# Membrane potential and gate scratch in a PSUM bank, 16 tokens moved between two convolution groups

### What is the reference?

```python
# layer 0: recurrent
h_next = tanh(x_t @ Wx.T + h @ Wh.T)          # the layer gives the h before the step
# layer 1: spiking
ut = a * (ut - st) + (1.0 - a) * (wx_t + st @ Vz)
st = (ut - 1.0 > 0)
# layer 2: mixture of experts, 2 shared (silu gated) and 8 routed (gelu), top 2
s = sigmoid(router_in @ W_router.T)
_, topk_idx = top_k(s + router_bias, 2)
gates = where(denom > 1e-9, s_sel / (denom + 1e-9), 0.5)
out = (shared_out / 2 + sum_e gelu(x @ r_w1[e].T) @ r_w2[e].T * gates_full[:, e]) / 4
# layer 3: causal convolution with 32 taps, projections, linear scan
conv = conv_b + sum(x_pad[:, k:k + L, :] * conv_w[k, 0] for k in range(32))
state = decay * state + dt * softplus(conv @ Wp_b) * (x @ Ws)
y = tanh(conv @ Wp_c) * state ; x = x + y @ Wo + bo
```

### What does the change do?

The taps of group 1 cover 240 tokens and not 256, and those of group 2 cover 144 and not 128. That leaves the sums of a group at most 2 x 240 columns of `dve_bank`, and 32 columns are free. In these lie now four buffers of 8 columns: `u_own` (the membrane in the slots where VectorE does the decay), `scores`, `chosen0` and `gate_a`. Where ScalarE does the decay, the membrane goes to `u_mem` in SBUF as before. The factor of the gates is formed by a tensor_scalar with `denom_ok` as a scalar per partition, in place of a scalar_tensor_tensor.

```diff
+MOVED = {2: 16}
+SUM_COLS = 2 * P - MOVED[2]
...
-        scores, select = sb("scores", [P, N_ROUTED]), sb("select", [P, N_ROUTED])
+        select = sb("select", [P, N_ROUTED])
...
-        chosen0, chosen, picked = sb("chosen0", [P, N_ROUTED]), sb("chosen", [P, N_ROUTED]), sb("picked", [P, N_ROUTED])
+        chosen, picked = sb("chosen", [P, N_ROUTED]), sb("picked", [P, N_ROUTED])
...
-        gate_a = sb("gate_a", [P, N_ROUTED])
...
-        conv_sums = [dve_bank[:, kd * 2 * P:(kd + 1) * 2 * P] for kd in range(KD)]
+        conv_sums = [dve_bank[:, kd * SUM_COLS:(kd + 1) * SUM_COLS] for kd in range(KD)]
+        beside = lambda j: dve_bank[:, KD * SUM_COLS + j * N_ROUTED:KD * SUM_COLS + (j + 1) * N_ROUTED]
+        u_own = beside(0).rearrange("p (k n) -> p k n", k=KD)
+        scores, chosen0, gate_a = [beside(1 + j) for j in range(3)]
...
-        group = lambda q: slice(chunk(GROUPS[q][0]).start, chunk(GROUPS[q][1] - 1).stop)
+        group = lambda q: slice(chunk(GROUPS[q][0]).start - MOVED.get(q, 0), chunk(GROUPS[q][1] - 1).stop - MOVED.get(q + 1, 0))
...
-                    ins = nc.vector.scalar_tensor_tensor(gate_scale[own], denom_inv[own], unit, denom_ok[own], ALU.mult, ALU.mult)
+                    ins = nc.vector.tensor_scalar(gate_scale[own], denom_inv[own], unit, denom_ok[own, 0:1], ALU.mult, ALU.mult)
...
-                    nc.vector.tensor_tensor(u_mem[:], sums, minus_kept[s % 2][:], ALU.subtract).then_inc(membrane, 1)
+                    nc.vector.tensor_tensor(u_own if s < T - 1 and kept_by_dve(s) else u_mem[:], sums, minus_kept[s % 2][:], ALU.subtract).then_inc(membrane, 1)
...
-                    nc.vector.tensor_tensor(minus_kept[(s + 1) % 2][:], u_mem[:], minus_a[:], ALU.mult).then_inc(kept_dve, 1)
+                    nc.vector.tensor_tensor(minus_kept[(s + 1) % 2][:], u_own, minus_a[:], ALU.mult).then_inc(kept_dve, 1)
```

### What did one profiled run look like?

The page is one execution under the profiler, slowest core; times in us unless marked ns, Lnnn a source line. Parts: engine busy times, 40 slices in busy tenths (PEclk is TensorE's granted clock), DMA queues, the critical chain, the costliest instruction groups (busy, mean ns, idle before and its releaser), DMA issues.

```text
span 377.7 us, 22400 instructions; the slowest of 8 cores (371.4 to 377.7 us)
## 1 busy us (share of the span) xinstructions
PE 344.7 (91%) x8902; PEld 330.7 (88%) x8902; DVE 292.3 (77%) x1662; ACT 258.9 (69%) x1227; POOL 215.6 (57%) x411
## 2 busy tenths in 40 slices
PE   2779987999899999999999899999999998959894
PEld 2667877999899999999999899899899997959784
DVE  3767796768456799875567699989788989998885
ACT  4545676767567677776667787887777876874904
POOL 2566555912651266438743496579545766894762
PEclk9999999999999999999999999999999999998996
DMA  7995401002000100010002000010001001000003
GB/s 192 304 309 145 160 8 29 5 3 46 19 4 4 60 3 3 8 59 5 3 3 59 6 4 4 5 59 4 3 5 59 6 4 31 30 31 3 3 2 112
DMA packets 6872, 17.07 MB, mean 45 GB/s; under 512 B 1776, under 2 KB 3056, under 8 KB 6768
## 3 DMA queue, kind: packets, MB, share of 16 engines
q1 hardware_dynamic: 6688, 15.64, 14.0%
q10 hardware_dynamic: 80, 0.00, 0.0%
HBM read 14.55 MB, written 1.08 MB: 41 GB/s over the span
## 4 chain that ended last, share of the span: by engine, by line
PE 67%; DVE 18%; issue 5%; ACT 4%; DMA 3%; POOL 1%; DVEq 0%; POOLq 0%; ACTq 0%
PE rnn_bank L564 21%; PE hid_bank L564 19%; PE spike_bank L564 14%; PE y_bank L564 13%; DVE dve_bank L998 4%; DVE hid_lo L1110 2%; DVE u_mem L1035 2%; DMA gates_all<-gates_scratch 1%; DVE minus_kept L1049 1%; DMA small<-small_w 1%; DVE h_split L1044 1%; POOL hid L1229 1%; DVE spikes L1038 1%; ACT h_split L801 1%; DVE rows L1008 1%
## 5 line engine op out<-in xcount | busy, mean ns | idle before, releaser
L564 PE MATMUL rnn_bank<-h_split,wh_split 128*128 128x40 f16 (+3 forms) x3060 | 130.3, 182 | 11.7 <-ACT h_split L801 5.4
L564 PEld LDWEIGHTS rnn_bank<-h_split,wh_split 128*128 128x128 f16 x3060 | 109.6, 98 | 20.5 <-DVE h_split L1044 8.0
L564 PE MATMUL hid_bank<-stream_split,w_split 128*128 128x128 f16 (+1 forms) x1728 | 119.5, 214 | 4.0 <-DVE act_g L1090 4.0
L564 PEld LDWEIGHTS hid_bank<-stream_split,w_split 128*128 128x128 f16 x1728 | 92.7, 98 | 4.2 <-DVE act_g L1090 4.1
L564 PE MATMUL spike_bank<-spikes,v_split 128*128 128x40 f16 (+3 forms) x2040 | 92.1, 180 | 2.9 <-issue 2.0
L801 ACT ACTIVATE h_split<-rnn_bank 128x8 f16<-128x8 f32 x255 | 45.0, 176 | 70.8 <-PE rnn_bank L564 68.8
L564 PE MATMUL y_bank<-hid_hi,w_split 128*128 128x128 f16 (+1 forms) x864 | 90.4, 214 | 1.2 <-DVE hid_lo L1110 0.8
L1035 DVE TENSOR_TENSOR u_mem<-spike_bank,minus_kept 128x8 f32<-128x8 f32 x256 | 41.7, 163 | 64.0 <-PE spike_bank L564 59.3
L1229 POOL TENSOR_TENSOR hid<-hid,gates_all 128x256 f32<-128x256 f32 (+1 forms) x72 | 58.2, 810 | 41.7 <-ACT hid L831 22.4
L1240 POOL TENSOR_TENSOR tap_sum<-tap_sum,tap_product 128x128 f32<-128x128 f32 (+2 forms) x114 | 65.5, 584 | 26.9 <-ACT tap_product L854 26.6
L564 PE MATMUL y_bank<-hid_lo,w_split 128*128 128x128 f16 (+1 forms) x432 | 74.5, 214 | 0.0
(11 more groups left out here) (141 smaller groups left out, 447.9 us busy)
## 6 DMA issues: line engine op xcount, KB each, us to landing
rows<-big_w SPq DMA_DIRECT2D x14, 512.0 KB, 8.8
gates_all<-gates_scratch SPq DMA_DIRECT2D x7, 512.0 KB, 3.8
stream<-x_t SPq DMA_DIRECT2D x1, 896.0 KB, 12.9
small<-small_w SPq DMA_DIRECT2D x1, 772.0 KB, 7.5
gates_all<-gates_scratch SPq DMA_DIRECT2D x2, 256.0 KB, 4.2
out_t<-stream SPq DMA_DIRECT2D x2, 256.0 KB, 2.8
small<-small_w SPq DMA_DIRECT2D x1, 507.0 KB, 10.8
small<-small_w SPq DMA_DIRECT2D x1, 384.0 KB, 3.5
```

The costliest lines, as they stand in the source:

```text
L564: last = nc.tensor.matmul(out, w, v, start=first and j == 0, stop=j == len(pairs) - 1, skip_group_check=True)
```

### What were the times without the change?

| | |
|---|---|
| device time, median of 3 runs | 380.06 us (379.8 to 382.62) |
| span of the profiled execution, slowest core (7) | 377.7 us |
| spans of the other cores | 371.4 to 376.3 us |
| TensorE matmul / weight load busy | 344.7 us (91%) / 330.7 us (88%) |
| VectorE busy | 292.3 us (77%), 1662 instructions |
| ScalarE busy | 258.9 us (69%) |
| GpSimd busy | 215.6 us (57%) |
| chain that ended last, by engine | TensorE 67%, VectorE 18%, ScalarE 4%, GpSimd 1% |

### What happened to the run time?

Faster: a run takes 1.5% less time than it did.

The changed kernel takes 375.17 us (median of 4 runs, 374.78 to 376.02), the kernel before 381.08 us beside it (4 runs, 379.8 to 382.62): ratio 0.9846, 95% interval 0.9809 to 0.9883. Run again it was 375.69 us (6 runs) against 380.4 us (23 runs), ratio 0.9876 [0.9836, 0.9917]. The forecast of 373.7 us against 380.06 us was a ratio of 0.983.

What follows compares the result with a forecast made beforehand. TensorE bounds most of the middle; elsewhere it idles for VectorE, held by GpSimd's operations. Terms 2.3 + 1.4 + 1.7 + 0.3 - 1.0 = 4.7 us, plus 1.7 us clock: 380.06 - 6.4 = 373.7 us; 8-in-10 range 368.5 to 379.5 us.

Steps and rivals of the forecast that it cites:

- The decay: VectorE's 136 decays: 156 ns each for 224, 9.2 us less VectorE work, no cost taken for the PSUM input.
- The last chunk's gates: Seven gate operations from select to gates: 3.59 us down to 1.09, of which 2.3 us was taken as won.
- so all of it reaches that release: Last chunk: the gates' 2.5 us saving reaches VectorE's release of TensorE at 339.7 us, unless something else holds.
- The three places: TensorE's waits at 228.05, 239.44 and 317.94 us (0.46, 0.81, 1.06 us): 1.4 us won together.
- The remaining gaps: The 6.7 us left in 21 waits behind the h_split subtraction: a quarter won, 1.7 us; bounds 0 and 6.7.
- The 16 tokens: Tokens moved from group 1's taps to group 2's: 0.3 us credited; bounds -0.7 and +0.6.
- Waits that come back: hid_lo and weight pieces, reached earlier, may wait for the same GpSimd operation: 1.0 us taken off.
- the 13 to 20 forecast: Sign of the forecast: VectorE's busy time over the kernel down by 13 to 20 us.
- the wait only moves: Rival: a two-input operation follows each held one and waits for the same GpSimd operation; 378.4 us, chance 0.17.
- The clock: Core 7, 340 to 345 us: a shorter gap avoids TensorE's fall to the lower clock, 1.7 us; bounds 0 and 1.7.
- the prediction's formula: Time lost to the clock: one minus the granted clock, times the stretch; (1-0.66) x 5 = 1.7 us on core 7.

Runs made afterwards that it cites:

- the half with u_own: Only the 16 tokens moved and the membrane of VectorE's decays in PSUM, gate scratch in SBUF, against the kernel before: 376.81 us, ratio 0.9927.
- second comparison: The changed kernel run again, unaltered, beside 23 runs of the kernel before: 375.69 us against 380.4 us, ratio 0.9876.
- the gates' half: Only the 16 tokens moved, gate scratch in PSUM and gate_scale's new form, membrane in SBUF, against the kernel before: 376.45 us, ratio 0.9908.

### Why the prediction came out as it did

**The decay** went as reasoned: 154 ns for 224 on core 7, nothing for the PSUM input. The Trainium skill's fixed cost of a PSUM source ("VectorE: DVE Perf Modes", "The TRN2 errata"), some 65 ns more (an estimate from its cycles), doesn't show: 155 ns in the median on core 7, against 156 with both inputs in SBUF. Of 9.2 us of VectorE's work the half with u_own brought 1.3 us between steps 130 and 244, and a ratio of 0.9927.

**The last chunk's gates, 2.3 us, is the term that was mis-sized.** The work did shrink: the same seven operations took 3.59 us and take 1.36 us (0.15, 0.21, 0.21, 0.15, 0.20, 0.28, 0.16), against 1.09 expected; the four with a scalar per partition kept 0.20 to 0.28 us. The cast between them gave back 0.25 us. What failed is "so all of it reaches that release". On seven cores the wait shrank from 2.6 to 2.1 us, so 0.5 us, and only on core 7, with its 4.1 us, by 2.0 us. The prediction named what is late next (hid_hi behind a full GpSimd), but bounded it by the time at which act_t ended before, 2.1 us ahead of the second gating product, on the one core whose gap was unusually long (and then took 2.3 us, above its own bound). On core 2 the same two operations leave 0.02 us:

```profile
335.68 0.26 ACT L827 ACTIVATE act_t<-hid_bank 128x128 f32<-128x128 f32 x1
335.96 0.29 DVE L1090 SCALAR_TENSOR_TENSOR act_g<-act_t,hid_bank 128x128 f32<-128x128 f32 x1
```

Besides, the gap ends with the first gating product (on core 7 at 339.39 us), and ahead of that VectorE does a hid_lo. The hid_hi that it reads was ready 0.95 us before it on seven cores, 3.05 us before it on core 7, and 0.03 us before it on all cores after the change. So on the seven the chain through GpSimd and ScalarE was almost as late as VectorE, and the kernel before showed it. The kernel with GpSimd shortened in the chunk before confirms the chain: 2.1 becomes 0.3 us.

**The three places, 1.4 us**: 0.46 and 0.81 us are gone, 1.06 became 0.66 us, all three as reasoned, 1.7 us together. **The remaining gaps, 1.7 us**: on core 7 the wait behind h_split fell from 8.0 to 5.2 us, so 1.5 us besides the two places; over the eight cores the mean fell by 3.5 us in all. Each half of the change takes 1.7 us of it. Not all of that reaches the end: the stretch of steps 130 to 244 shortened by 2.0 us. Waits put down to issue rose from 4.3 to 4.9 us in the mean, but the cores of one kernel differ by more (3.2 to 6.3 us).

**The 16 tokens, 0.3 us**: nothing (1.0005). **Waits that come back, 1.0 us off**: they do, at a modest size. On core 7 hid_lo's mean rose from 497 to 511 ns (84 x 14 ns = 1.2 us), w_split's from 442 to 470 ns (42 x 28 ns = 1.2 us); in the mean of the eight cores they rose by 23 and 22 ns, 2.8 us together. With the cast, that is much of why VectorE's busy time fell by 11.6 us and not by the 13 to 20 forecast. The rival "the wait only moves" is refuted: the first half of its condition, a two-input operation right behind, costs 2.4 us of work, not all.

**The clock, 1.7 us.** On core 7 it came as said, and the runs bear the reason out. In the kernel before three of the eight cores (0, 3 and 7) fell to the lower level at the end of the last chunk's gap or within 1.5 us behind it. Over all profiles here the gap was 1.9, 2.6 or 4.1 us on 62 cores, and 28 of them had this fall; it was 1.7 us or less on 50 cores (those of the changed kernel among them), and none had it. So 34 of the 62 had the gap without the fall; what decides that stays open. Later falls, 16 to 18 us behind the gap's end, come in both groups: with GpSimd short in the chunk before the last, three cores have one. Whether they have to do with the gap is not shown. Core 0 of the kernel before, behind its gap of 2.6 us, and core 0 with the gap down to 0.3 us, behind the gap and 16 us later (the columns of the earlier trace rows):

```profile
338.00:340.00 2.00, 1.76 (x26) 1.76 (x27) 2.00 (x9) 1.52 (x5) 2.00 (x5) 0.64 0.00 0
...
330.00:334.00 4.00, 3.80 (x99) 3.66 (x96) 4.00 (x17) 3.19 (x13) 3.56 (x9) 1.00 0.03 6
346.00:348.00 2.00, 1.63 (x6) 1.64 (x7) 1.98 (x7) 1.56 (x2) 0.33 (x1) 0.64 0.00 0
```

Over the timed runs of the second comparison the mean clock rose from 0.9883 to 0.9920, on every core. By the prediction's formula that is an estimate of (1 - 0.9883) x 375.7 - (1 - 0.9920) x 371.7 = 1.4 us of the 4.0 us by which the mean span fell. Most of the rise goes with the gates, which shorten the gap: 0.9910 with their half alone, 0.9893 with u_own's, 0.9885 for the kernel before beside them.

So the forecast of 6.4 us stands beside 5.9 us measured (381.08 to 375.17), though on seven cores 1.8 us of the 2.3 us for the last chunk never came. What filled its place are the middle stretch, with 2.0 us in the mean of the cores, and the clock, which every core's mean shows and not only core 7's. That the sum came so near is in part luck. In the second comparison the slowest core gained 4.7 us, and the forecast's ratio of 0.983 lies just outside that interval.

### What carries over to other kernels?

If small VectorE operations show a median of 0.15 us and a maximum near the length of GpSimd's operations, see how many of their streams lie in SBUF: one input, or the output of a cast, in spare PSUM columns frees them at no cost. Only what lies in a stretch where the waiting engine is not held by something else comes through, so read the wait on every core, not on the slowest, and ask the next chain for its end after the change. And before a variant is judged by its time, look at whether added entries in an instruction stream moved a pause in front of a critical instruction; here that went with 0.0055 of the ratio, nearly what one half of the change brought.

### What did the runs show of the hardware?

VectorE has pauses of 0.10 to 0.23 us between instructions, put down to issue, in front of the 316th, the 700th and the 1084th entry of its stream as the trace counts them, 384 apart, in kernels with 1985 and with 1987 entries. (In the changed kernel and the one with the gates' half none shows at the 1084th, where VectorE has just waited 0.20 us for TensorE; one of 0.12 us stood elsewhere, on one core.) Three waits for reached semaphores, executed within the first 20 us, so moved the one at 197 us ahead of a critical instruction, and the ratio went from 0.9927 to 0.9982; an extra copy with its waits did the same (0.9989), and the same copy on ScalarE did not (0.9925). What the pause is was not seen.

A VectorE operation of 8 elements with both inputs in SBUF stood for up to 0.84 us. Each of the 30 long ones on core 0 lay under a GpSimd operation, and 29 ended 0.02 to 0.03 us after it. With one input in PSUM none takes more than 0.17 us, and which of the two it is doesn't matter (means of 153 to 156 and 150 to 153 ns).

TensorE's granted clock went from its upper to its lower level at or right behind the last chunk's gap on 28 of the 62 cores whose gap was 1.9 to 4.1 us, and on none of the 50 with 1.7 us or less.
